# Attention B begun with the first half of the tokens; the second half's expert results added, and its moments taken, inside B's steps

## Chip, cores and metric

One core of a Trainium2 chip. The metric is device time in microseconds (us) for one execution of the whole program; lower is better.

## The reference, cut to what matters

The input `x` is 64 sequences of 64 tokens of width 128, so 4096 tokens, and six blocks are added to it, one after the other:

```python
x = x + _L0_xattn_ref(_layernorm(x, axis=-1), ctx_1024, ...)             # attention A and feed-forward F
x = x + _L0_attn_ref(_layernorm(x, axis=-1), ...)                        # a state-space scan
x = x + _L0_ffn_ref(_layernorm(x, axis=-1), ...)                         # experts U: best 2 of 8
x = x + _L1_xattn_ref(_layernorm(x, axis=-1), ctx_1024, ctx_1024, ...)   # attention B
x = x + _L1_attn_ref(_layernorm(x, axis=-1), ...)                        # attention C
x = x + _L1_ffn_ref(_layernorm(x, axis=-1), ...)                         # experts V: best 1 of 8
```

What matters here is the seam between the third and the fourth. The experts' block gives each token the weighted sum of two expert results. Attention B normalises each token by its own mean and variance, makes queries from it, and keys and values from a context of 128 rows for each sequence, with 16 heads of 8.

## The kernel before

The tokens stay on the chip as `X`, 32 tiles of 128 tokens (two sequences each). The phases follow one another on every engine: attention A, F, the scan, experts U, attention B, attention C, experts V. Each phase has a function for each engine, and an engine's instructions run strictly in the order in which its functions write them; semaphores order the engines against each other. SyncE (SP) issues the large loads, GpSimd (POOL) the indirect stores.

**Experts U** (`experts("U")`). The two results of each token make 64 tiles' worth of rows, and with the padding of 8 experts in each half of the tokens there are 80 tiles of rows, 40 for the first half of the tokens (tiles 0 to 15 of `X`) and 40 for the second. All 80 go through a loop that is written out in full (`in_order`, 82 steps): SP loads the rows of a tile into a ring of 8 buffers (`load`, L1568), each when the store of the tile 8 places earlier has landed; PE turns them (L1665), multiplies up (L1673) and, two steps later, down (L1684); ACT evicts (L1728, L1736); DVE copies the next weights (`take_weights`, L1897, after reading the expert's number into a register), and adds the bias and multiplies by the token's weight (`bias_down`, L1909 and L1913); POOL stores the result rows by token to device memory (L1968).

When the first 40 tiles have been stored, SP gathers their results back, chunk by chunk (`gather`, L1597; a chunk is 4 tiles of `X`, two transfers of 256 KB), and DVE adds them to `X` in its steps 50 to 61 (`add_up`, L1921; `statistics`, L254). For the second half this comes after the loop: SP waits for all stores, gathers chunks 4 to 7, and DVE adds them (two adds of 128x512 a chunk) and takes four statistics a chunk.

**Attention B** (`attention("B")`). Only then does DVE go on: it clears the value tiles `vsb` and `vones` (`clear`, L610 to L614) and takes the moments of all 32 tiles (`moments_vector`: the variance L259 to L269, a square root on ACT in L291, a correction L273 to L279). `norm` (L295) normalises a tile, PE transposes it together with its context `ctxb` (L377, L383), ACT evicts (`turned`, L760), PE projects (L393 to L404), ACT evicts keys and values (L771 to L783), DVE the queries (L640), POOL spreads them by head (L843), DVE casts them (L645). The heads go in two groups: row scores (L443, L452), their row maximum on DVE (L652), column scores (L489, L494, L499), the exponential on ACT (L803), the weighing of values (L531, L538), the division on DVE (L666, L668), the output projection (L548), the residual add and its statistics on DVE (L681, L254).

A step t works on tiles t to t + 3, so each engine's order matters. On PE: column scores of t (first group), transposes of t + 2, row scores of t + 1, output projection of t - 1, column scores of t (second group; they need the exponentials of the first), projections of t + 2, the values. On DVE: row maximum of t + 1, residual of t - 1, normalisation of t + 3, queries of t + 2, second row maximum, division of t. On ACT: exponentials, `turned` of t + 2, exponentials, keys and values of t + 2. The function `steps` writes out the steps -1 to 2 and the last ones and puts the rest into a loop of two steps a turn. SP loads the contexts for two tiles ahead; the first two loads (`sync_first`) come after the gathers:

```python
            def sync(sp):
                if own:
                    return
                if a == "B":
                    sync_first(sp)
                with sp.Fori(0, (TILES - 2) // 2) as i:
                    for p in range(2):
                        sp.wait_ge(Z["tr_done"], base["tr_done"] + 2 * i + p + 1)
                        load(sp, 2 * i + p + 2, p)
```

Of the kernel before, what the change touches and what calls it, by code (L numbers as in the profile page):

```python
# [10 lines left out]
ALU = mybir.AluOpType  # L11
# [37 lines left out]
MASKED = -float(2 ** 100)  # L49
NORMS = ("A", "F0", "F1", "U", "B", "C", "V")  # L50
TOP = 30.0
# [13 lines left out]
def build(nc, src, out):  # L65
    with ExitStack() as ctx:
# [130 lines left out]
        with ExitStack() as w:  # L197
            gxT = sb("gxT", [P, 2, CHUNK], stack=w)
            XN = sb("XN", [P, TILES // GT, 2, GT, XW], stack=w)
            LG = sb("LG", [P, GT, EXPERTS], stack=w)  # L200
            v8 = sb("v8", [P, GT, 8], stack=w)
            i8 = sb("i8", [P, GT, 8], U32, stack=w)
            i8f = sb("i8f", [P, GT, 8], stack=w)
            gd = sb("gd", [P, 2, GT], stack=w)
            ge = sb("ge", [P, 2, GT], stack=w)
            gs = sb("gs", [P, GT], stack=w)
            oh = sb("oh", [P, 2, GT, EXPERTS], stack=w)
            ohs = sb("ohs", [P, 2, 2, GT, EXPERTS], stack=w)
# [12 lines left out]
            tab = sb("tab", [P, MAXT * EXPERTS], stack=w)  # L221
            tab2 = sb("tab2", [P, MAXT, EXPERTS], stack=w)
            eid_f = sb("eid_f", [P, MAXT], stack=w)
            row_f = sb("row_f", [P, MAXT], stack=w)
            eids_i = sb("eids_i", [P, MAXT], U32, stack=w)
            rows_i = sb("rows_i", [P, MAXT], U32, stack=w)
            ends_i = sb("ends_i", [P, BATCHES, EXPERTS], U32, stack=w)
            xin = sb("xin", [P, NIN, XW], stack=w)
            exT = sb("exT", [P, 2, P], stack=w)
            wcur = sb("wcur", [P, NW, DFF + FF], stack=w)  # L230
            hT = sb("hT", [P, NW, FF, P], stack=w)
            ysb = sb("ysb", [P, NYS, D], stack=w)
            yb = sb("yb", [P, 4, 2, YT, D], stack=w)

# [36 lines left out]
        def correct_root(dve, n, rstd_out):  # L271
# [7 lines left out]
            return nc.vector.tensor_tensor(rstd_out, n(1), n(0), ALU.mult)  # L279

        def moments_vector(dve, tag):

# [14 lines left out]

        def steps(eng, step, last):

            head = 3  # L300
            turns = (last - head - 2) // 2
# [15 lines left out]
        LAST = TILES - 1  # L317


        def attention(a):  # L320
# [35 lines left out]
            def sync(sp):  # L356
                if own:
                    return
                if a == "B":
                    sync_first(sp)  # L360
                with sp.Fori(0, (TILES - 2) // 2) as i:
# [255 lines left out]
            def vector(dve):  # L617
                if a != "A":
                    clear(dve)
# [71 lines left out]
                def step(t, p=None):  # L691
# [31 lines left out]
                    if a == "A" and has(t + 2):  # L723
                        nc.vector.tensor_copy(kb[:, parity(t, p), :], keybias[:, bass.ds(BPT * (t + 2), BPT)])
                    dve.drain()
                    if a == "A" and isinstance(t, int) and t == LAST - 1:
                        feed["most_variance"](dve)
                    if a == "A" and isinstance(t, int) and t == LAST:
                        feed["most_moments"](dve)

                if a != "A":
                    moments_vector(dve, a)
# [5 lines left out]
                if a == "A":  # L738
                    nc.vector.tensor_copy(kb[:, 0, :], keybias[:, 0:BPT])
                steps(dve, step, LAST)  # L740
                residual(LAST)
# [5 lines left out]
            def scalar(act):  # L747
                if a != "A":
                    moments_scalar(act, a)
# [57 lines left out]
                def step(t, p=None):  # L807
# [15 lines left out]
                    if has(t + 2):  # L823
                        keys_out(t + 2, p)
                        values_out(t + 2, p)
                    if a == "A" and isinstance(t, int) and t == LAST:
                        moments_scalar(act, "F0")
# [3 lines left out]
                values_out(0)  # L831
                steps(act, step, LAST)

# [669 lines left out]
        def experts(m):  # L1503
# [21 lines left out]
            if m == "V":  # L1525
# [13 lines left out]
            B_T, B_UP, B_DN, B_LG, B_RK = (0, 1), (2, 3, 4, 5), (6, 7), (2, 3), (4, 5)  # L1539

            def in_order(eng, step):
# [8 lines left out]
            def sync(sp):  # L1550
# [49 lines left out]

                def stores_landed(tiles):
                    for p in range(NYS):
                        sp.wait_ge(Z[f"st{p}"], base[f"st{p}"] + 16 * tiles // NYS)

                rows_there(1)
                for j in range(NTB, NT):
                    load(j, j % NIN)
                    if j == GATHER:
                        stores_landed(NTB)
                    if GATHER <= j < GATHER + YC // 2:  # L1610
# [3 lines left out]

                stores_landed(NT)
                for c in range(YC // 2, YC):
# [83 lines left out]
            def scalar(act):  # L1700
# [40 lines left out]
                def step(j, q):  # L1741
                    if inner(j + 1, 0, NT):
                        evacuate(j + 1, (q + 1) % NIN)
                    if inner(j, 0, NT):
                        activate(j, q)

                evacuate(0, 0)
                in_order(act, step)

            def vector(dve):  # L1750
# [164 lines left out]

                def add_up(c, k):

                    x = X[:, c * YT:(c + 1) * YT, :]
                    if k == 0:
                        dve.wait_ge(Z[f"yb_in{c % 4}"], base[f"yb_in{c % 4}"] + 16 * K * (c // 4 + 1))  # L1920
                    last = nc.vector.tensor_tensor(x, x, yb[:, c % 4, k, :, :], ALU.add)  # L1921
                    if k == K - 1:
                        last.then_inc(Z["yb_used"], 1)

                def statistics(c):
                    if K == 2:
                        for t in range(c * YT, (c + 1) * YT):
                            take_stats(X, t)

                def step(j, q):  # L1930
# [5 lines left out]
                    if 0 <= c < YC // 2:  # L1936
                        dve.drain()
                        if part < K:
                            add_up(c, part)
# [12 lines left out]
                dve.drain()  # L1952
# [25 lines left out]

            return dict(sync=sync, tensor=tensor, scalar=scalar, vector=vector, gpsimd=gpsimd)

# [124 lines left out]
        feed["ahead"].update(states)  # L2105
        phases = [attention("A"), feed, states, experts("U"), attention("B"), attention("C"), experts("V")]
        block = ctx.enter_context(nc.Block())
# [144 lines left out]
```

## Time and profile before

| | us |
|---|---|
| median of 3 runs | 1956.24 (1955.26 to 1957.47) |
| profiled execution, its own time | 1957.68 |
| its span, first to last instruction | 1955.9 |
| busy: PE, DVE, ACT, POOL | 1633.7, 1291.8, 976.9, 811.3 |
| mean granted clock of PE | 0.921 |

The profile is one execution as the hardware profiler saw it. A row of an order of time gives the start and duration, the engine, the line of the kernel, the operation with its tiles (out<-in) and shapes, how many instructions are merged, and in brackets the engine's idle time just before with what ended it ("issue": nothing that the profile shows). PEld is PE's weight load, SPq are the transfers that SP issues; the times of SPq are those of issue. A granted clock of 1.00 is 2.4 GHz, one of 0.50 is 1.2 GHz.

### The profile page before, as it was taken

The page shows a single profiled execution, that of the slowest core. Times are in us where ns is not written, and L with a number is a line of the kernel's source. Part 1 is how long each engine was busy: PE and PEld are TensorE (multiplying, and loading weights), DVE is VectorE, ACT ScalarE, POOL GpSimd, SP SyncE. Part 2 cuts the span into 40 slices and gives each one's busy share as a digit, 9 for nine tenths or more (in the row PEclk, how much of TensorE's full clock was granted, in tenths as well). Part 3 has the DMA queues.
Part 4 walks back from the last instruction along what each step waited for, and adds up shares of the span by engine and source line. Part 5 has one row for each costly group of instructions (what it writes and reads, how often), then busy time and mean ns, then how long its engine had stood idle before and what let it go on. Part 6 is the DMA issues. An engine that isn't in the chain of part 4 may idle for free.

```text
span 1955.9 us, 55979 instructions
## 1 busy us (share of the span) xinstructions
PE 1633.7 (84%) x20443; PEld 1088.0 (56%) x20475; DVE 1291.8 (66%) x2784; ACT 976.9 (50%) x2260; POOL 811.3 (41%) x557
## 2 busy tenths in 40 slices
PE   4999997668779878977755999499999879998696
PEld 3777775433333333432244888376666556666586
DVE  5666665849889888989973446455555556666533
ACT  2555556567667676666422555243433333332354
POOL 0111113626777787677636744211111022231563
PEclk9999998888889889989966999699999989998698
DMA  5000030000000000000002332200000300000233
GB/s 141 15 16 13 16 108 2 1 1 1 0 1 1 1 0 1 0 0 1 0 31 67 91 100 57 63 18 13 13 16 13 101 3 0 0 0 2 66 90 109
DMA packets 91586, 57.26 MB, mean 29 GB/s; under 512 B 15880, under 2 KB 85379, under 8 KB 91456
## 3 DMA queue, kind: packets, MB, share of 16 engines
q1 hardware_dynamic: 80128, 40.87, 8.1%
q0 software_dynamic: 7168, 12.71, 2.0%
q10 hardware_dynamic: 4160, 2.10, 0.4%
q8 instruction: 63, 1.03, 0.2%
q14 instruction: 67, 0.55, 0.1%
HBM read 38.71 MB, written 19.01 MB: 30 GB/s over the span
## 4 chain that ended last, share of the span: by engine, by line
PE 62%; issue 10%; DVE 7%; POOL 7%; POOLq 5%; ACT 3%; DMA 3%; SPq 2%; DVEq 2%; ACTq 0%
PE PS L494 7%; PE PS L1215 6%; PE PS L1684 4%; PE PS L531 4%; PE PS L1673 4%; PE PS L499 4%; PE PS L538 3%; PE PS L521 3%; PE PS L1161 2%; PE PS L452 2%; POOL hC L1480 2%; POOL rows_by_expert L1958 2%; PE PS L548 2%; PE PS L395 2%; PE PS L472 2%
## 5 line engine op out<-in xcount | busy, mean ns | idle before, releaser
L843 POOL TENSOR_TENSOR qexp<-qT,mask 128x512 f32<-128x512 f32 (+1 forms) x96 | 127.3, 1326 | 711.6 <-DVE qT L640 449.9
L1480 POOL TENSOR_TENSOR hC<-hs,Cb 128x1024 f32<-128x1024 f32 x128 | 301.8, 2357 | 131.7 <-DVE hs L1402 80.3
L1402 DVE TENSOR_TENSOR_SCAN hs<-dA,PS 128x512 f32<-128x512 f32 x256 | 297.4, 1203 | 1.9 <-POOL hC L1480 1.9
L1215 PE MATMUL PS<-hC,ident 128*128 128x512 f32 x512 | 265.0, 643 | 10.8 <-POOL hC L1480 7.9
L652 DVE TENSOR_REDUCE negm<-PS 128x8 bf16<-128x1024 f32 (+1 forms) x160 | 194.9, 1218 | 57.4 <-PE PS L452 53.2
L803 ACT ACTIVATE pT<-PS 128x512 f32<-128x512 f32 x192 | 107.4, 595 | 163.2 <-PE PS L499 103.0
L1313 ACT ACTIVATE dA<-delta,Aneg 128x504 f32<-128x504 f32 x256 | 167.9, 705 | 28.1 <-DVE delta L1360 27.6
L1395 DVE TENSOR_TENSOR PS<-u,PS 128x512 f32<-128x512 f32 x256 | 163.5, 684 | 13.0 <-PE PS L1227 6.6
L1215 PEld LDWEIGHTS PS<-hC,ident 128*128 128x128 f32 x512 | 102.6, 206 | 121.3 <-issue 100.4
L1684 PE MATMUL PS<-E_W,hT 128*128 x1024 | 141.8, 282 | 13.5 <-issue 11.1
L494 PE MATMUL PS<-qexp,kT 32*128 32x256 f32 x1024 | 144.9, 400 | 3.9 <-ACT pT L800 1.6
L1736 ACT ACTIVATE hT<-PS,wcur 128x128 f32<-128x128 f32 x512 | 145.2, 374 | 2.1 <-PE PS L1673 2.1
L1673 PE MATMUL PS<-exT,wcur 128*128 128x128 f32 x1024 | 141.1, 282 | 5.0 <-DVE wcur L1897 2.5
L1684 PEld LDWEIGHTS PS<-E_W,hT 128*128 128x128 f32 x1024 | 125.0, 192 | 25.9 <-issue 25.4
L800 ACT ACTIVATE pT<-PS,kb 128x256 f32<-128x256 f32 x256 | 100.3, 474 | 71.9 <-PE PS L499 71.9
L1673 PEld LDWEIGHTS PS<-exT,wcur 128*128 128x128 f32 x1024 | 128.7, 197 | 8.2 <-issue 4.4
L1331 ACT ACTIVATE Cb<-PS 128x512 f32<-128x512 f32 x128 | 75.2, 587 | 112.4 <-PE PS L1231 90.8
L1958 POOL DMA_INDIRECT rows_by_expert<-XN,idx_g x96 | 93.8, 977 | 78.6 <-DVE idx_g L1827 49.9
L1728 ACT ACTIVATE exT<-PS 128x128 f32<-128x128 f32 x128 | 35.5, 277 | 159.0 <-PE PS L1665 157.8
L645 DVE CAST qexp<-qexp 128x512 bf16<-128x512 f32 (+1 forms) x96 | 49.5, 516 | 92.8 <-POOL qexp L843 92.8
L1968 POOL DMA_INDIRECT rows_by_token_U<-ysb,xin x80 | 80.4, 1004 | 69.2 <-DVE ysb L1913 58.4
L494 PEld LDWEIGHTS PS<-qexp,kT 32*128 32x128 f32 x1024 | 87.9, 184 | 36.9 <-issue 25.3
(280 smaller groups left out, 3319.1 us busy)
## 6 DMA issues: line engine op xcount, KB each, us to landing
xin<-rows_by_expert SPq DMA_DIRECT2D x128, 65.0 KB
ctxb<-in_ctx SPq DMA_DIRECT2D x64, 128.0 KB, 2.1
E_W<-in_ffn_W SPq DMA_DIRECT2D x32, 256.0 KB, 5.3
yb<-rows_by_token_U SPq DMA_DIRECT2D x16, 256.0 KB, 4.1
rows_by_expert<-zrows SPq DMA_DIRECT2D x32, 65.0 KB
X<-in_x ACTq DMA_DIRECT2D x4, 512.0 KB, 6.7
yb<-rows_by_token_V SPq DMA_DIRECT2D x8, 256.0 KB, 3.3
out<-X SPq DMA_DIRECT2D x8, 256.0 KB, 2.7
```

The costliest lines, as they stand in the source:

```text
L494: nc.tensor.matmul(PS[:, B_ST + i, b * 256:(b + 1) * 256], kT[rows, p, b * CTX:(b + 1) * CTX], qexp[rows, p, b * 256:(b + 1) * 256], start ...
L652: nc.vector.tensor_reduce(m, sc, AX_X, ALU.max, negate=True).then_inc(Z["negm_ready"], 1)
L843: nc.gpsimd.tensor_tensor(qexp[:, p, 0:QN].rearrange("p (b h q) -> p b h q", b=BPT, h=HG), qT[:, p, :].rearrange("p (b q) -> p b q", b=BPT ...
L1215: last = nc.tensor.matmul(PS[:, B_Y[m], :], ident[:], hC[:, n % NX, m, :], start=n == 0, stop=n == DSTATE - 1)
L1313: last = nc.scalar.activation(dA[:, g % NA, m, :, 1:], delta[:, q, m, :].rearrange("p (b q) -> p b q", q=SEQ)[:, :, 1:], ACT.Exp, scale=An ...
L1395: nc.vector.tensor_tensor(PS[:, B_X + m, :], u[:, q, m, :], PS[:, B_B, :], ALU.mult).then_inc(Z["bx_ready"], 1)
L1402: nc.vector.tensor_tensor_scan(hs[:, n % NH, m, :], dA[:, n % NA, m, :, :].rearrange("p b q -> p (b q)"), PS[:, B_X + m, :], 0.0, ALU.mult ...
L1480: nc.gpsimd.tensor_tensor(hC[:, n % NX, :, :], hs[:, n % NH, :, :], Cb[:, n % 2, :].unsqueeze(1).to_broadcast([P, HALVES, CHUNK]), ALU.mul ...
L1673: last = nc.tensor.matmul(PS[:, B_UP[q % NW], f * P:(f + 1) * P], wcur[:, q % NW, f * P:(f + 1) * P], exT[:, q % 2, :], start=True, stop=True)
L1684: last = nc.tensor.matmul(PS[:, B_DN[q % 2], 0:D], hT[:, q % NW, f, :], E_W2[:, bass.ds(e, 1), f, :].rearrange("p a d -> p (a d)"), start= ...
L1736: last = nc.scalar.activation(hT[:, q % NW, f, :], PS[:, B_UP[q % NW], f * P:(f + 1) * P], ACT.Relu if m == "U" else ACT.Gelu, bias=wcur[: ...
L1958: pool.indirect_dma_start(xs, bass.IndirectOffsetOnAxis(idx_g[:, g, c, k:k + 1], 0), XN[:, g, c, k, :], None).then_inc(Z[f"scat{g % 2}"], 16)
```

## The change

Attention B starts when only the first half of `X` is complete. The moments of the first half are taken inside U's steps (variance in DVE's step 62, root in ACT's step 64, correction in DVE's step 66; `clear` in DVE's step 68). SP issues `sync_first` ahead of its wait for all stores. The adds and statistics of the second half become pieces in DVE's steps 0 to 7 of B; the second half's variance, root and correction go into steps 8 (DVE), 9 (ACT) and 10 (DVE), ahead of the normalisation of tile 16 in step 13. ACT waits for all stores before its step -1 of B, as its later tiles lie where the stores read. The buffer `yb` of the gathered results moves in memory so that it lies beside `pT`. DVE and ACT write out B's steps -1 to 12 in place of -1 to 2.

```diff
+            beside_pT = sb("beside_pT", [P, 2192], stack=w)
             yb = sb("yb", [P, 4, 2, YT, D], stack=w)
...
+        def half_variance(dve, ts):
+            variance(dve, lambda k: stats[:, ts, k], lambda k: nt[:, k, ts], mean[:, ts], s("var_ready"))
+
+        def half_root(act, ts, tag):
+            act.wait_ge(s("var_ready"), NORMS.index(tag) + 1)
+            nc.scalar.activation(nt[:, 1, ts], nt[:, 0, ts], ACT.Sqrt).then_inc(s("root_ready"), 1)
+
+        def half_correct(dve, ts, tag):
+            dve.wait_ge(s("root_ready"), NORMS.index(tag) + 1)
+            correct_root(dve, lambda k: nt[:, k, ts], rstd[:, ts])
+            dve.drain()
...
-        def steps(eng, step, last):
-            head = 3
+        def steps(eng, step, last, head=3):
...
+        BODY = YC + 5
+        FIRST, SECOND = slice(0, TB), slice(TB, TILES)
...
             def sync(sp):
                 if own:
                     return
-                if a == "B":
-                    sync_first(sp)
...
             def vector(dve):
-                if a != "A":
+                if own:
                     clear(dve)
...
                     dve.drain()
+                    if a == "B" and isinstance(t, int) and t >= 0:
+                        c, k = divmod(t, 2)
+                        if c < YC // 2:
+                            experts_u["piece"](dve, YC // 2 + c, k)
+                        if t == YC:
+                            half_variance(dve, SECOND)
+                        if t == YC + 2:
+                            half_correct(dve, SECOND, "B1")
...
-                if a != "A":
+                if own:
                     moments_vector(dve, a)
...
-                steps(dve, step, LAST)
+                steps(dve, step, LAST, BODY if a == "B" else 3)
...
             def scalar(act):
-                if a != "A":
+                if own:
                     moments_scalar(act, a)
...
+                    if a == "B" and isinstance(t, int) and t == YC + 1:
+                        half_root(act, SECOND, "B1")
...
-                steps(act, step, LAST)
+                if a == "B":
+                    experts_u["stores_landed"](act)
+                steps(act, step, LAST, BODY if a == "B" else 3)
...
             GATHER = NTB + NIN
+            NORM_AT = GATHER + 2 + (K + 1) * YC // 2
...
+            def piece(dve, c, k):
+                add_up(dve, c, k)
+                dve.drain()
+                if k == K - 1:
+                    statistics(c)
...
-                stores_landed(NT)
+                if m == "U":
+                    phases[4]["sync_first"](sp)
+                stores_landed(sp, NT)
                 for c in range(YC // 2, YC):
                     gather(c)
...
+                    if m == "U" and j == NORM_AT + 2:
+                        half_root(act, FIRST, "B0")
...
+                    if m == "U" and j == NORM_AT:
+                        half_variance(dve, FIRST)
+                    if m == "U" and j == NORM_AT + 4:
+                        half_correct(dve, FIRST, "B0")
+                    if m == "U" and j == NORM_AT + 6:
+                        phases[4]["clear"](dve)
...
-                for c in range(YC // 2, YC):
-                    for k in range(K):
-                        add_up(c, k)
-                        dve.drain()
-                    statistics(c)
+                if m == "V":
+                    for c in range(YC // 2, YC):
+                        piece(dve, c, 0)
                 dve.drain()
```

## Rows read from the trace of the kernel before

**Rows 1.** Busy time in stretches: span, PE, PEld, DVE, ACT, POOL, granted clock, DMA share, GB/s.
```profile
1200.00:1232.96 32.96, 31.41 (x263) 29.65 (x261) 16.10 (x48) 20.74 (x75) 16.60 (x17) 1.00 0.20 54
1232.96:1257.22 24.26, 0.00 (x1) 0.00 (x0) 14.28 (x47) 0.23 (x1) 2.34 (x3) 0.59 0.38 97
1257.22:1268.00 10.78, 8.72 (x44) 6.10 (x44) 2.69 (x6) 2.92 (x11) 1.72 (x2) 0.50 0.08 24
1268.00:1277.00 9.00, 8.94 (x165) 6.15 (x165) 4.29 (x7) 4.54 (x9) 1.39 (x2) 1.00 0.08 20
```
**Rows 2.** The chain that ended last, inside the hole: start, duration, what.
```profile
1241.11 0.69 DVE X L1921
...
1242.66 0.87 DVE stats L254 x4
```
**Rows 3.** DVE in order of time, from the end of U to B's first normalisation.
```profile
1233.48 0.29 DVE L1913 TENSOR_SCALAR ysb<-ysb,xin 128x128 f32<-128x128 f32 x1
...
1251.06 1.87 DVE L610 MEMSET vsb<- 128x2176 f32 x1 [0.56 <-issue]
...
1253.49 0.27 DVE L624 MEMSET rec<- 128x256 f32 x1 [0.16 <-issue]
1253.86 0.22 DVE L259 TENSOR_TENSOR nt<-stats 128x32 f32<-128x32 f32 x1
...
1255.76 0.19 DVE L273 TENSOR_TENSOR nt<-nt 128x32 f32<-128x32 f32 x1 [0.30 <-ACT nt L291]
...
1256.82 0.60 DVE L295 TENSOR_SCALAR xn<-X,mean,rstd 128x128 f32<-128x128 f32 x2
```
**Rows 4.** The transfers that SP issues, in order of time.
```profile
1237.23 5.16 SPq L1597 DMA_DIRECT2D yb<-rows_by_token_U  x8
...
1242.43 64.59 SPq L346 DMA_DIRECT2D ctxb<-in_ctx  x9
```
**Rows 5.** One of the stretches of 1 us (columns as in rows 1), the last with transfers.
```profile
1246.00:1247.00 1.00, 0.00 (x0) 0.00 (x0) 0.93 (x2) 0.00 (x0) 0.00 (x0) 0.50 0.78 213
```
**Rows 6.** PE in order of time: the transposes of tile 2 in B's step 0.
```profile
1269.77 0.28 PE L377 MATMUL PS<-ident,xn 128*128 128x128 f32 x1
```
**Rows 7.** The experts' loop in order of time, DVE and then PE.
```profile
1141.35 0.29 DVE L1909 TENSOR_TENSOR ysb<-PS,b2b 128x128 f32<-128x128 f32 x1 [2.01 <-PE PS L1684]
...
1170.25 0.29 DVE L1909 TENSOR_TENSOR ysb<-PS,b2b 128x128 f32<-128x128 f32 x1 [0.41 <-issue]
...
1171.77 0.43 DVE L1897 COPY wcur<-E_W 128x516 f32 x1
...
1201.20 0.29 DVE L1909 TENSOR_TENSOR ysb<-PS,b2b 128x128 f32<-128x128 f32 x1 [0.41 <-issue]
...
1202.34 0.43 DVE L1897 COPY wcur<-E_W 128x516 f32 x1 [0.48 <-issue]
...
1226.97 0.43 DVE L1897 COPY wcur<-E_W 128x516 f32 x1 [0.49 <-issue]
...
1228.58 1.06 PE L1673 MATMUL PS<-exT,wcur 128*128 128x128 f32 x8
```
**Rows 8.** One step of B in order of time: ACT, DVE and PE.
```profile
1287.70 1.08 ACT L803 ACTIVATE pT<-PS 128x512 f32<-128x512 f32 x2 [1.24 <-PE PS L499]
...
1288.92 1.22 DVE L652 TENSOR_REDUCE negm<-PS 128x8 bf16<-128x1024 f32 x1 [1.28 <-PE PS L452]
1290.24 0.29 DVE L681 TENSOR_TENSOR X<-X,PS 128x128 f32<-128x128 f32 x1
...
1289.23 0.39 PE L489 MATMUL PS<-irep,qkadd 64*128 64x512 bf16 x2
...
1291.07 0.44 PE L393 MATMUL PS<-xT,B_Wq 128*128 128x128 f32 x2
```
**Rows 9.** ACT in order of time, in the phase of the scan.
```profile
436.09 1.28 ACT L892 ACT_TABLE_LOAD   x1
437.38 0.21 ACT L892 ACTIVATE fnt<-fnt 128x8 f32<-128x8 f32 x1
437.61 1.28 ACT L1313 ACT_TABLE_LOAD   x1
```

More of the change, by code:

```diff
@@ L49 @@
 MASKED = -float(2 ** 100)
-NORMS = ("A", "F0", "F1", "U", "B", "C", "V")
+NORMS = ("A", "F0", "F1", "U", "B0", "B1", "C", "V")
 TOP = 30.0
@@ L317, in build @@
         LAST = TILES - 1
+        BODY = YC + 5
+        FIRST, SECOND = slice(0, TB), slice(TB, TILES)
+        experts_u = {}
         def attention(a):
@@ L1538, in experts, with stores_landed, add_up, statistics @@
             GATHER = NTB + NIN
+            NORM_AT = GATHER + 2 + (K + 1) * YC // 2
             B_T, B_UP, B_DN, B_LG, B_RK = (0, 1), (2, 3, 4, 5), (6, 7), (2, 3), (4, 5)
+            def stores_landed(eng, tiles):
+                for p in range(NYS):
+                    eng.wait_ge(Z[f"st{p}"], base[f"st{p}"] + 16 * tiles // NYS)
+            def add_up(dve, c, k):
+                x = X[:, c * YT:(c + 1) * YT, :]
+                if k == 0:
+                    dve.wait_ge(Z[f"yb_in{c % 4}"], base[f"yb_in{c % 4}"] + 16 * K * (c // 4 + 1))
+                last = nc.vector.tensor_tensor(x, x, yb[:, c % 4, k, :, :], ALU.add)
+                if k == K - 1:
+                    last.then_inc(Z["yb_used"], 1)
+            def statistics(c):
+                if K == 2:
+                    for t in range(c * YT, (c + 1) * YT):
+                        take_stats(X, t)
+            def piece(dve, c, k):
+                add_up(dve, c, k)
+                dve.drain()
+                if k == K - 1:
+                    statistics(c)
             def in_order(eng, step):
@@ L1599, in gather @@
                                      ).then_inc(Z[f"yb_in{c % 4}"], 16)
-                def stores_landed(tiles):
-                    for p in range(NYS):
-                        sp.wait_ge(Z[f"st{p}"], base[f"st{p}"] + 16 * tiles // NYS)
                 rows_there(1)
@@ L1608, in sync @@
                     if j == GATHER:
-                        stores_landed(NTB)
+                        stores_landed(sp, NTB)
                     if GATHER <= j < GATHER + YC // 2:
@@ L1914, in bias_down @@
                     last.then_inc(Z["y_ready"], 1)
[L1916 to L1928, printed above, removed]
                 def step(j, q):
@@ L1938, in step @@
                         if part < K:
-                            add_up(c, part)
+                            add_up(dve, c, part)
                         else:
                             statistics(c)
+                    if m == "U" and j == NORM_AT:
[4 more added lines that the diff above has]
+                        phases[4]["clear"](dve)
                 take_weights(0, 0)
@@ L1977, in gpsimd @@
                             scatter(g, k, c)
-            return dict(sync=sync, tensor=tensor, scalar=scalar, vector=vector, gpsimd=gpsimd)
+            return dict(sync=sync, tensor=tensor, scalar=scalar, vector=vector, gpsimd=gpsimd, piece=piece,
+                        stores_landed=lambda eng: stores_landed(eng, NT))
         count = {"loaded": 0, "late": 0}
@@ L2105, in build @@
         feed["ahead"].update(states)
-        phases = [attention("A"), feed, states, experts("U"), attention("B"), attention("C"), experts("V")]
+        experts_u.update(experts("U"))
+        phases = [attention("A"), feed, states, experts_u, attention("B"), attention("C"), experts("V")]
         block = ctx.enter_context(nc.Block())
```

## The prediction

> **What bounds the kernel now.** I read the table of stretches first, then the chain of waits across the longest hole it shows, then each engine there in order of time. Around the seam between the experts' phase U and attention B, TensorE (PE) is full on both sides and does nothing between them [rows 1]: 31.41 us busy of 32.96 at the end of U, 0.00 of the 24.26 us that follow, 8.72 of 10.78 at the half clock (0.50) while B's pipeline fills, 8.94 of 9.00 once B runs. So a microsecond of idle PE at the seam is a microsecond of the kernel, and so is one of stall inside B; VectorE (DVE) and ScalarE (ACT) work in B beside PE.
>
> The hole is one chain. When the last store of expert rows has landed, SyncE (SP) begins at 1237.23 to gather the second half of the tokens [rows 4]; DVE adds from 1241.11 on, in four chunks of two adds and four statistics [rows 2]; then it clears B's value tiles (1251.06 to 1253.49), takes the moments of all 32 tiles (from 1253.86) and normalises the first at 1256.82 [rows 3]; PE follows 0.40 us later, at 1257.22 [rows 1]. Tile 0 needs none of it but its own moments: its tokens are of the first half, which was added up during U.
>
> **The change, part by part.** T0 is the end of PE's last expert matmul, 1232.96 before.
>
> *Removed: PE's wait at the seam.* After the change tile 0 waits only for the end of DVE's last expert step, 1233.48 + 0.29 = 1233.77, a drain (0.16, the idle time ahead of the memset shown), the memset of the reciprocals (0.27) and the way from normalisation to PE (0.40) [rows 3]: PE starts at T0 + 1.64 in place of T0 + 24.26. That is -22.6 us.
>
> *Contexts, moved on SP's queue.* The first two context loads now go ahead of the wait for the stores, beside the last expert tiles; they are there in time for tiles 0 and 1. But the eight gathers (5.16 us of issue) stay, and the loads for tiles 2 and 3 stand behind them where those of tiles 0 and 1 stood (1242.43) [rows 4]. With the same bytes in the queue the DMA engines were busy until about 1246.8 [rows 5], so tile 2's context comes at about T0 + 13.9. Before, PE reached the transposes of tile 2 12.55 us after its first ones (1257.22 to 1269.77 [rows 6]), at the half clock; after, that would be T0 + 14.2 at the half clock, and down to T0 + 9.8 if the short hole keeps the clock full, as 8.72 us of PE work would take 4.36. In the second case PE waits for the context instead. Both come out near T0 + 14: the fill counts as 0, and could give back up to 4.4 if the contexts came early. This load is what is late next, with PE's row scores of tile 1 queued behind it.
>
> *Moved into U's steps 62, 66 and 68, on DVE.* The variance of the first half (1253.86 to 1255.76 less 0.30 of waiting: 1.60 us), its correction (1255.76 to 1256.82: 1.06) and the clear (2.43) [rows 3]; half the columns save little of such short operations. DVE has no cover there: in a step without extra work it goes from the bias to the next weight copy in 1.14 us, of which 0.48 is idle while the expert's number is read; with an add in between the same way takes 1.52 [rows 7]. An add with its drain is 0.78 (1241.11 to 1242.66 is two [rows 2]), so 0.78 of work cost 0.38. The new additions end in a drain or in a short reciprocal, so almost none of the read hides behind them (0.3 in all): 1.60 + 1.06 + 2.43 - 0.3 = 4.8 us more. PE has some slack at the loop's end: the last weight copy ends at 1227.40 and is read at 1228.58 [rows 7], 1.2 us. So U ends 3.6 us later; the ends are 1.0, if PE's own waits for rows hide more, and 4.8. Queued behind DVE are the weight copies for PE and the results that GpSimd (POOL) stores; SP refills the ring of eight input tiles only when a store has landed, and that is a rival.
>
> *Moved into U's step 64, on ACT*: the root with its table load, 1.5 us, or 2.8 with a load behind it, when PE is held back by the variance anyway: 0, at most 1.5.
>
> *ACT's new wait for all stores* stands ahead of its evictions for tile 1. The stores have landed at T0 + 4.3 [rows 4]; ACT comes there only after tile 0's transposes and projections, not before about T0 + 4. I count 0, up to 0.5, with PE's projection of tile 1 behind it. POOL has its last stores ahead of B's first expansion, as before: 0.
>
> *Moved into B's steps 0 to 8 and 10, on DVE.* The wait for the gathers costs 0: the first piece comes after PE has passed the transposes of tile 2, whose context was issued behind them. Each step has a place: DVE idles 1.28 us ahead of the next row maximum [rows 8]. An even step's add needs 0.78 and some 0.1 to start and fits; an odd one also takes four statistics (0.87 [rows 2]), 1.75 in all, 0.47 too long. The maximum (over at 1290.14) would then be over at 1290.6, and PE uses it only behind the projections of 1291.07; the residual add after it, which frees the bank that these projections write, ends at 1290.53 and would at 1291.00. So 0; without that cover 4 x 0.47 and 0.3 for step 8's variance, 2.2 us.
>
> *Moved into B's step 9, on ACT.* The root needs its own function table, and the exponential then its table again. The trace has that triple: a load at 436.09, a root, a load until 437.61 + 1.28 = 438.89, 2.80 us [rows 9]. ACT idles 1.24 us ahead of the exponentials that it delays; they start 1.56 later and, 1.08 long, end at 1290.34 in the step shown, while PE wants them at 1289.23 [rows 8]: 1.1 us of stall, once. The ends are 0 and 2.8. The Trainium skill ("ScalarE: Activation LUTs", section "What ACT_TABLE_LOAD costs") has a dearer rule: 1283 ns for the load and about 1380 ns of drain at every switch. By it the triple takes about 5.5 us, by estimate, and the sum would be 2.7 worse; the rows agree on the 1.28 of the load and show no such drain.
>
> DVE and ACT have 10 more steps written out in place of loop turns. No row prices that; the expert loop is written out over 82 steps and shows no gap in a step but that read, so 0.
>
> *Sum*: -22.6 + 3.6 + 1.1 = -17.9 us. The profiled execution took 1957.68 us (span 1955.9 and 1.8 around it), 1.4 above the median of the runs, 1956.24. I take the sum off the median: **1938.3**.
>
> **The rivals.**
> 1. *The clock falls again.* B's pipeline fills with gaps, then PE waits for tile 2's context; if the clock is at 1.2 GHz after that, B's first full steps run at half of 2.4. After the old hole it was half for the whole 10.78 us of the fill [rows 1]; as much of full work costs 5.4 us: 1943.7. Against it: a first hole of 1.6 us in place of 24. Chance 0.15.
> 2. *The contexts are early* and the clock stays full: 4.4 less, 1933.9. Against it: the DMA engines' busy time. Chance 0.12.
> 3. *A dearer switch of functions.* If each of step 9's two loads held ACT as long again as its own 1.28 us [rows 9], the stall would be 2.6 longer: 1940.9. The triple, without a pause, speaks against it. Chance 0.04. (It is the case that the rule of the Trainium skill describes.)
> 4. *Slower: the experts' ring starves.* The place is steps 62 to 79 of U. If DVE's lateness makes the stores so late that every input tile is late, PE waits in each step and not once. A starved step is in the trace: DVE waited 2.01 us for PE at 1141.35 instead of 0.41 [rows 7], 1.60 more. Eighteen of them, 28.8 us in place of 3.6, give -22.6 + 28.8 + 1.1 = +7.3: 1963.5. It decides from 1.2 us a step on. Against it: late stores go with late reading, and before such steps came one or two at a time. Chance 0.05.
> 5. *The wait only moves*: ACT's wait for the stores or SP's gathers hold the first tiles so long that nothing is gained, 1956. The times above leave room for a few microseconds only. Chance 0.03.
>
> **How the numbers follow.** The forecast has 0.61; its bounds (U late by 1.0 to 4.8, step 9 by 0 to 2.8, pieces up to 2.2) span 1934.6 to 1943.4. With rivals 1 and 2 I give 1933.5 to 1944.5 and leave out rivals 4 and 5 and sums of several bad terms. A change of 0.2%, 3.9 us, is about what a measurement of this kernel can tell from none. Faster by more: 0.61 + 0.15 + 0.12 + 0.04 = 0.92; within it 0.03; slower 0.05.
>
> **What would show it.** In the profile after: a hole of PE between the last expert matmul and B's first transposes of about 1.6 us; U's steps from 62 on longer by three to five microseconds in all, with DVE's weight copies as PE's releaser; PE's transposes of tile 2 waiting for the context if the clock stayed full; two table loads around a root in B's step 9, with one PE stall near 1.1 us; the other steps of B as long as before. I am wrong at the seam if the hole stays above 5 us, in the loop if U grows by over 6, in B if steps 0 to 8 are all longer.

## The result, and the profile after

The changed kernel takes **1944.81 us** (median of 4 runs, 1943.70 to 1946.36), the kernel before on the same chip 1956.86: a ratio of 0.9938, 95% interval 0.992 to 0.9956. It is faster, by 12 us, 0.6%. The forecast was 17.9 us faster, and the time lies 0.3 us above the range. The profiled execution took 1943.7 us (span 1941.8).

The table of stretches, cut as [rows 1] was: the last 32.96 us of U, the seam, the fill up to tile 2's context, B's step 0, step 1 (same columns).

```profile
1205.52:1238.48 32.96, 28.91 (x227) 27.46 (x227) 16.61 (x52) 16.81 (x64) 14.76 (x15) 0.95 0.20 53
1238.48:1240.10 1.62, 0.00 (x2) 0.00 (x1) 1.16 (x5) 0.00 (x0) 1.21 (x2) 1.00 0.01 0
1240.10:1252.54 12.44, 8.48 (x61) 6.02 (x61) 3.98 (x8) 5.24 (x13) 3.06 (x3) 0.86 0.71 190
1252.54:1262.80 10.26, 10.26 (x163) 7.31 (x163) 4.27 (x7) 2.71 (x8) 1.04 (x1) 0.83 0.06 17
1262.80:1272.00 9.20, 9.20 (x169) 6.47 (x167) 6.04 (x12) 3.74 (x10) 1.04 (x1) 1.00 0.05 16
```

The hole of 24.26 us [rows 1] is 1.62 us. But the first row, where PE was busy for 31.41 of 32.96 us at full clock, now has 28.91 at 0.95, and step 0 has 0.83. PE in order of time, of the rows with a wait those that matter here, shows where U lost it and what the fill waits for:

```profile
1200.06 1.13 PE L1720 MATMUL PS<-exT,wcur 128*128 128x128 f32 x8 [1.11 <-issue]
...
1209.56 1.13 PE L1720 MATMUL PS<-exT,wcur 128*128 128x128 f32 x8 [0.66 <-issue]
...
1216.53 1.44 PE L1720 MATMUL PS<-exT,wcur 128*128 128x128 f32 x8 [2.62 <-issue]
...
1240.10 0.33 PE L389 MATMUL PS<-ident,xn 128*128 128x128 f32 x1 [1.62 <-DVE xn L308]
...
1252.54 0.44 PE L395 MATMUL PS<-ident,ctxb 128*128 128x128 f32 x2 [1.79 <-DMA ctxb<-in_ctx]
```

"Issue" stands there as what ended the wait of the up matmuls, but the weight copy that each reads ended just before. DVE in order of time, from the two steps with correction and clear:

```profile
1208.03 0.18 DVE L280 TENSOR_TENSOR rstd<-nt 128x16 f32<-128x16 f32 x1
1209.03 0.43 DVE L1946 COPY wcur<-E_W 128x516 f32 x1 [0.82 <-issue]
...
1212.91 1.87 DVE L622 MEMSET vsb<- 128x2176 f32 x1 [0.40 <-issue]
...
1215.03 0.15 DVE L626 MEMSET vones<- 128x8 f32 x4
1216.00 0.43 DVE L1946 COPY wcur<-E_W 128x516 f32 x1 [0.81 <-issue]
```

These two copies end at 1209.46 and 1216.43, and PE starts 0.10 us behind each. Where the work ahead of a copy ends in a drain, the idle time in which the expert's number is read is 0.82 us, not the 0.48 of [rows 7]. SP's transfers, as in [rows 4]:

```profile
1242.56 5.05 SPq L1646 DMA_DIRECT2D yb<-rows_by_token_U  x8
1247.98 5.58 SPq L360 DMA_DIRECT2D ctxb<-in_ctx  x3
```

And B where the second half's root stands, ACT first, then PE and the clock in stretches, most of 2 us. ACT takes the root at the end of its step 9, so what it holds back are the next exponentials. Below, a step of B is measured on PE, from one tile's transposes to the next tile's; step 0 begins with tile 2's. The one with this stall, from tile 12's (1345.46) to tile 13's (1357.53), is called step 9 here and in the expectations, after the root that causes the stall.

```profile
1343.75 0.45 ACT L803 ACTIVATE vsb<-PS 128x128 f32<-128x128 f32 x2 [2.06 <-PE PS L550]
1344.20 1.28 ACT L287 ACT_TABLE_LOAD   x1
1345.49 0.22 ACT L287 ACTIVATE nt<-nt 128x16 f32<-128x16 f32 x1
1345.73 1.28 ACT L823 ACT_TABLE_LOAD   x1
1347.02 1.08 ACT L823 ACTIVATE pT<-PS 128x512 f32<-128x512 f32 x2
```

```profile
1348.16 0.39 PE L501 MATMUL PS<-irep,qkadd 64*128 64x512 bf16 x2 [1.14 <-ACT pT L823]
```

```profile
1348.00:1350.00 2.00, 1.84 (x18) 1.24 (x19) 0.79 (x3) 0.51 (x3) 0.00 (x0) 1.00 0.00 0
1350.00:1352.00 2.00, 2.00 (x11) 1.68 (x8) 0.00 (x0) 1.06 (x2) 0.00 (x0) 0.58 0.00 0
1352.00:1354.00 2.00, 2.00 (x51) 1.55 (x50) 0.48 (x2) 0.66 (x2) 1.04 (x1) 0.57 0.00 0
1354.00:1362.00 8.00, 7.92 (x117) 5.48 (x115) 5.38 (x12) 3.00 (x7) 0.00 (x0) 1.00 0.06 16
```

The stall is 1.14 us, as forecast. But some 2 us after PE is back the granted clock falls to near 0.5 (1.2 GHz) for most of 4 us, with PE busy throughout, and step 9 takes 12.07 us where the second step before it and the second behind it take 9.28: some 2.8 more, 1.14 of it the stall and the rest the clock.

Four lengths, read the same way from every profiled execution below, hold what the change touches: **U** from the start of its last add (1193.03 before, 1192.82 after) to PE's last expert matmul, the **seam** from there to B's first transposes, the **fill** from these to tile 3's, and **B** from tile 3's to tile 31's.

| us, profiled execution | U | seam | fill | B | sum | against before |
|---|---|---|---|---|---|---|
| before | 39.93 | 24.26 | 21.39 | 257.50 | 343.08 | |
| after | 45.66 | 1.62 | 22.70 | 260.28 | 330.26 | -12.8 |
| the same again (run 5) | 45.01 | 1.71 | 21.01 | 260.25 | 327.98 | -15.1 |
| 1 root covered | 44.99 | 1.75 | 23.16 | 257.46 | 327.36 | -15.7 |
| 2 contexts first | 44.97 | 1.77 | 18.19 | 260.25 | 325.18 | -17.9 |
| 3 clear in the fill | 42.15 | 1.45 | 24.94 | 258.69 | 327.23 | -15.9 |
| 4 moments spread | 45.72 | 1.69 | 22.73 | 258.78 | 328.92 | -14.2 |
| 9 moments at the end | 42.37 | 4.11 | 26.71 | 258.71 | 331.90 | -11.2 |
| 6 all moved | 40.70 | 2.68 | 19.27 | 257.45 | 320.10 | -23.0 |
| 10 all moved, later | 39.94 | 4.07 | 19.26 | 257.53 | 320.80 | -22.3 |

What lies outside these lengths (span less sum) varied from 1607.5 to 1616.3 us between the profiled executions, though no kernel of the table changes anything there. So single executions are compared by this table, and times by medians. The two don't agree closely: the profiled executions of runs 1, 5 and 6 were the fastest of theirs, those of runs 2, 9 and 10 the slowest, and the table has one execution of each.

### The profile page after: what moved, and what is told of

Same layout as the page of the kernel before. It is cut to its first block, busy times and chain, and to the rows that moved or that the text cites. A ratio compares the mean times of both kernels' runs of the same rounds, so it can differ in the third digit from the quotient of the medians.

```text
span 1941.8 us, 55839 instructions
## 1 busy us (share of the span) xinstructions
PE 1635.7 (84%) x20443; PEld 1090.8 (56%) x20475; DVE 1292.0 (67%) x2796; ACT 981.1 (51%) x2263; POOL 811.1 (42%) x557
## 4 chain that ended last, share of the span: by engine, by line
PE 62%; issue 10%; DVE 8%; POOL 6%; POOLq 5%; ACT 3%; DMA 2%; DVEq 2%; SPq 2%; ACTq 0%
PE PS L506 7%; PE PS L1239 6%; PE PS L1731 4%; PE PS L543 4%; PE PS L1720 4%; PE PS L511 4%; PE PS L550 3%; PE PS L533 3%; PE PS L1185 2%; PE PS L464 2%; POOL hC L1504 2%; PE PS L560 2%; PE PS L407 2%; PE PS L484 2%; POOL rows_by_expert L1997 2%
```

## The experiments

Theory 1: the forecast's mechanisms are right, and what is missing are stalls of PE in three places (U's loop, tile 2's context, step 9), each dearer than itself. Its rivals are named in the expectations. All edits are to the changed kernel, if nothing else is said. The ratios of runs 1 to 4 (0.9935 to 0.9945) all lie in the changed kernel's own interval, so by time none of these four edits shows a gain; what each did is read from the trace.

### 1. The root of step 9 between keys and values

```diff
                         keys_out(t + 2, p)
+                        if a == "B" and isinstance(t, int) and t == YC + 1:
+                            half_root(act, SECOND, "B1")
                         values_out(t + 2, p)
-                    if a == "B" and isinstance(t, int) and t == YC + 1:
-                        half_root(act, SECOND, "B1")
```

> The changed kernel, with the second half's root in B's step 9 put ahead of the eviction of the values instead of behind it, where ACT waits 2.06 us for PE anyway. The changed kernel's step 9 took 12.07 us (from 1345.46 to 1357.53) where its neighbours take 9.1 to 9.3. Theory 1 (a stall of PE costs its own time and, behind it, a few us at half clock): no wait of PE for the exponential and no half clock in 1350 to 1354, the step at about 9.3 us, 2.8 us less. Theory 2 (the 1.1 us of the stall are all that this root costs; the rest of the step has another cause, such as DVE's correction or the second half's normalisations): the step at about 10.9 us, 1.1 less.

Measured: 1941.32 us, ratio 0.9942 (0.9923 to 0.9962). B takes 257.46 us, step 9 of it 9.28. ACT in order of time shows why: the first load and the root fill the wait for the values, and only the second load is left in the way.

```profile
1338.95 0.38 ACT L792 ACTIVATE kT<-PS 128x256 bf16<-128x256 f32 x1
1339.35 1.28 ACT L287 ACT_TABLE_LOAD   x1
1340.64 0.21 ACT L287 ACTIVATE nt<-nt 128x16 f32<-128x16 f32 x1
1341.39 0.45 ACT L803 ACTIVATE vsb<-PS 128x128 f32<-128x128 f32 x2 [0.54 <-PE PS L550]
1341.85 1.28 ACT L823 ACT_TABLE_LOAD   x1
```

So the 2.8 us of step 9 are the root's place, as theory 1 had it.

### 2. The contexts of tiles 2 and 3 ahead of the gathers

```diff
                 load(sp, 0)
                 load(sp, 1)
+                if a == "B":
+                    for t in (2, 3):
+                        sp.wait_ge(Z["tr_done"], base["tr_done"] + t - 1)
+                        load(sp, t)
```

(and the loop of `sync` starts at tile 4.)

> The changed kernel, with SP's context loads for tiles 2 and 3 ahead of the eight gathers. Theory 1: PE's wait of 1.79 us for tile 2's context goes, and with it the half clock of about 3.4 us in B's step 0 (granted clock 0.68 and 0.50 in 1254 to 1258): from B's first transposes to those of tile 3 about 19.2 us instead of 22.7, 3.5 less. Theory 2 (the half clock comes from the gaps of the fill, whatever the contexts do): 1.8 less. If the gathers, now later, are late for DVE's first piece, B's step 0 grows instead.

Measured: 1941.66 us, ratio 0.9935 (0.9918 to 0.9952). The fill is 18.19 us in place of 22.70 (19.2 expected), PE doesn't wait for a context, and its clock is 1.00 from 1196 to 1262, even behind the clear's stall in U. The pieces in B's steps don't suffer from the later gathers: steps 1 to 8 take 9.12 to 9.29. Not all of the 4.5 us is the queue position of the two loads: every other execution of the table has a stretch at half the clock within the fill, and this one has none. Runs 6 and 10, with the same order of loads and such a stretch (0.83 over 10.32 us), have fills of 19.27 and 19.26; by them the position is worth 3.4 us against the first execution, 1.7 against run 5.

### 3. The clear behind B's first normalisations

```diff
-                    if m == "U" and j == NORM_AT + 6:
-                        phases[4]["clear"](dve)
...
                 norm(1)
+                if a == "B":
+                    clear(dve)
+                    nc.vector.memset(rec[:], 0.0).then_inc(Z["ones_ready"], 1)
                 dve.drain()
                 spread(0)
```

(ACT's wait for it goes ahead of the first `values_out`.)

> The changed kernel, with the clear of the value tiles moved from DVE's step 68 of U to just behind the normalisation of tile 1, where DVE was idle from 1240.1 to 1243.8, with ACT's wait for it put ahead of the eviction of tile 0's values. Theory 1: in U the wait of PE of 2.62 us and the half clock behind it (0.80, 0.50, 0.85 in 1216 to 1222) go: U ends 3.5 to 4.5 us earlier. Theory 2 (PE's slack at the loop's end hides part of the clear; what is left is paced by DVE's other work): 1.5 to 2.4 us earlier. The fill of B stays as it is: the clear ends ahead of tile 0's queries.

Measured: 1942.23 us, ratio 0.994 (0.9921 to 0.9959). U is 3.5 us shorter than after (2.9 than in run 5), and the stall of 2.62 is gone: the clear alone was 3.0 us between two copies (4.98 in place of 1.98). But the fill, which was expected to stay as it was, is 2.2 longer. Tile 2's context moved up with U's end, though not all the way (14.57 us behind PE's last expert matmul, 14.06 after), and the wait for it is 2.52 us in place of 1.79. Then the clock falls for longer, and what is left of step 0 takes 11.81 us in place of 10.26. The stretches of this kernel about the end of the wait:

```profile
1246.00:1248.00 2.00, 0.17 (x2) 0.00 (x0) 0.41 (x1) 0.95 (x2) 0.00 (x0) 1.00 0.97 250
1248.00:1250.00 2.00, 1.30 (x14) 0.62 (x14) 0.17 (x1) 0.49 (x1) 0.00 (x0) 0.99 0.07 20
1250.00:1252.00 2.00, 2.00 (x10) 1.18 (x8) 1.30 (x2) 0.00 (x0) 0.00 (x0) 0.50 0.24 66
1252.00:1254.00 2.00, 2.00 (x14) 1.85 (x13) 0.00 (x0) 1.09 (x2) 0.00 (x0) 0.50 0.00 0
1254.00:1256.00 2.00, 2.00 (x30) 1.67 (x32) 0.29 (x1) 0.62 (x2) 0.00 (x0) 0.50 0.00 0
```

U and fill together gained 1.3 of the 3.5 us; against run 5 they lost 1.1. Most of what U gave back went into the wait and the clock behind it.

### 4. The first half's moments in single short groups

```diff
-                    if m == "U" and j == NORM_AT:
-                        half_variance(dve, FIRST)
-                    if m == "U" and j == NORM_AT + 4:
-                        half_correct(dve, FIRST, "B0")
+                    if m == "U":
+                        spread_moments(dve, j - NORM_AT, FIRST, "B0")
```

(`spread_moments` does the same operations, one dependent group in each of steps 62 to 65 and 69 to 72, behind a drain each; the root moves to ACT's step 67.)

> The changed kernel, with the first half's variance and correction dealt out one stage to a step (steps 62 to 65 and 69 to 72, the root in ACT's step 67), so that the read of the next expert's number runs beside each stage. The two lumps took DVE 1.5 and 1.2 us beyond a usual step (1197.27 to 1199.53 and 1207.08 to 1209.03, where 0.77 is usual). If the lumps' cost is the read that they leave uncovered: a step grows by about 0.1 us, 0.8 us in all, and U ends about 1.9 us earlier. If short operations cost their own time wherever they stand: 0.3 a step, and nothing is won.

Measured: 1942.36 us, ratio 0.9945 (0.9928 to 0.9961). U is 45.72 us, as long as after. DVE in order of time, a step with a group of one operation, up to the copy behind it:

```profile
1201.58 0.29 DVE L1989 TENSOR_SCALAR ysb<-ysb,xin 128x128 f32<-128x128 f32 x1
1201.96 0.18 DVE L299 TENSOR_TENSOR nt<-nt 128x16 f32<-128x16 f32 x1
1202.74 0.43 DVE L1973 COPY wcur<-E_W 128x516 f32 x1 [0.60 <-issue]
```

Seven of the eight steps with a group take 2.37 to 2.45 us from copy to copy in place of 1.98 (the eighth, with another pause of 0.43, 2.73): about 0.4 each, even where the work is a single operation of 0.18 and a drain. So the lumps were not the fault; short operations cost their time wherever they stand in these steps.

### 5. The changed kernel once more

> The changed kernel once more, unaltered, beside the others of this call. Both theories: ratio to the kernel before 0.993 to 0.995, about 12 us. In its profile U ends 5 to 6 us later than before, step 9 of B has a stall of 1.14 us. Theory 1 (each such stall can be followed by a spell at the half clock, in some executions): whether a spell stands behind the stalls of U, of the context wait and of step 9 differs from that of the first profile in at least one of the three places. Theory 2 (the spells belong to the code): the same places at the half clock as in the first profile, step 9 12.07 us long.

Measured: 1942.37 us (1937.36 to 1944.21, 6 runs), ratio 0.994 (0.9924 to 0.9957). Step 9 has the same spell at half the clock (12.04 us), and so has U behind the clear. Step 0 has none: it takes 9.85 us where it took 12.33 with the longer wait and the spell. The stretches seam, fill to tile 2 and step 0, here with its wait for the context:

```profile
1235.39:1237.10 1.71, 0.01 (x2) 0.01 (x1) 1.22 (x5) 0.00 (x0) 1.29 (x2) 1.00 0.01 0
1237.10:1248.26 11.16, 9.10 (x60) 6.41 (x61) 3.44 (x8) 4.18 (x12) 3.06 (x3) 0.69 0.70 190
1248.26:1258.11 9.85, 8.92 (x166) 6.12 (x164) 4.88 (x8) 3.76 (x10) 1.04 (x1) 1.00 0.16 42
```

But it is not the same wait with another clock behind it. Here the lower clock came earlier and for longer, within the fill (0.69 over 11.16 us, where the first execution has 0.86 over 12.44). PE was slower on its way to the context, which came 14.07 us behind U's end as before, and so waited 0.93 us and not 1.79. There the lower clock cost little, since PE would have waited anyway; behind the wait nothing hides it (from the context on, step 0 takes 8.64 us here and 10.26 in the first execution). Theory 1's variation is there, in one of the three places; the size of the change is confirmed.

### 7 and 8. Four extra roots in the kernel before

The edit is to the kernel before (ACT's steps are written out up to 22 for it):

```diff
                         keys_out(t + 2, p)
                         values_out(t + 2, p)
+                    if a == "B" and isinstance(t, int) and t in (9, 13, 17, 21):
+                        nc.scalar.activation(nt[:, 5, :], nt[:, 1, :], ACT.Sqrt)
```

In run 8 the same two lines stand between `keys_out` and `values_out`.

> The kernel before with an extra square root on ScalarE at the end of B's steps 9, 13, 17 and 21, where the change puts its root; nothing else. Theory 1 (stall and a spell of the half clock behind it): four stalls of TensorE of about 1.1 us and behind some of them a spell of 3 to 4 us at half the clock, each 1.7 dearer; steps 9, 13, 17 and 21 are 10.4 or 12.1 us long in place of 9.3, together +4.4 to +11. Theory 2 (a stall costs itself alone): all four 10.4 us, +4.4 in all.

> The same four extra square roots, but each between keys and values of its step, where ScalarE waits for the projection of the values. Both theories: the table loads are hidden, no step is longer than 9.4 us, the time is that of the kernel before within 0.2%. If the loads themselves cost more than the wait that they fill, steps 9, 13, 17 and 21 are longer by a few tenths.

Measured: bare 1962.52 us, ratio 1.0044 (1.0028 to 1.006); covered 1956.87, ratio 1.0018 (1.0003 to 1.0032). The time from tile 3's to tile 31's transposes is 263.91 bare and 257.36 covered (257.50 before), so the loads themselves cost nothing in B; the covered median is 0.18% up without a step that shows it. Bare, PE's stall is the same to the hundredth each time (two of the four rows with a wait):

```profile
1363.78 0.39 PE L488 MATMUL PS<-irep,qkadd 64*128 64x512 bf16 x2 [1.14 <-ACT pT L802]
...
1401.82 0.39 PE L488 MATMUL PS<-irep,qkadd 64*128 64x512 bf16 x2 [1.14 <-ACT pT L802]
```

but the four steps take 10.48, 12.08, 10.48 and 10.48 us. The stretches behind the first, second and third stall:

```profile
1364.00:1370.00 6.00, 5.92 (x134) 4.29 (x132) 2.29 (x5) 2.15 (x7) 1.04 (x1) 1.00 0.00 0
...
1404.00:1408.00 4.00, 4.00 (x63) 3.09 (x64) 0.72 (x2) 1.38 (x4) 1.04 (x1) 0.58 0.00 0
...
1442.00:1448.00 6.00, 5.92 (x134) 4.35 (x134) 2.47 (x6) 2.19 (x6) 1.04 (x1) 1.00 0.00 0
```

One and the same stall costs 1.2 us or 2.8, within one execution. Theory 2 of run 7 (always 1.2) is out. Over all the profiled executions with a bare root there were ten such stalls (after, runs 2, 3, 4, 5, 9, and four here); behind four of them the clock fell. In the five executions without one (before, runs 1, 6, 8 and 10) it stayed at 1.00 from tile 3's to tile 31's transposes.

### 9. The first half's moments at U's end

```diff
-                    if m == "U" and j == NORM_AT:
+                    if m == "U" and j == NORM_AT + 17:
                         half_variance(dve, FIRST)
-                    if m == "U" and j == NORM_AT + 4:
+                    if m == "U" and j == NORM_AT + 18:
                         half_correct(dve, FIRST, "B0")
```

(the root goes behind ACT's step 79.)

> The changed kernel with one part alone undone: the first half's moments leave U's steps 62, 64 and 66 and go to its end (variance in VectorE's step 79, root on ScalarE behind step 79's activations, correction in VectorE's step 80), where VectorE waits for TensorE's last results. The clear stays in step 68. Theory 1 (VectorE sets the pace of U up to its end, so each added piece costs its full length less the hidden 0.4 us of the number's read): the copies' intervals of 3.48, 2.38 and 3.16 us fall to 2.0 to 2.1, the 4.98 of the clear stays; U ends 2.4 to 3 us earlier than in the changed kernel, 2.7 to 3.3 later than before; the seam is at most 1 us longer (2.7); ratio 0.992 to 0.9935. Theory 2 (the forecast: 1.2 us of slack at the loop's end): U ends only 1.5 to 2 us earlier than in the changed kernel.

Measured: 1941.18 us (1936.35 to 1947.56, 6 runs), ratio 0.9914 (0.9897 to 0.9931). U is 2.6 to 3.3 us shorter than in the two executions of the changed kernel, by theory 1 (2.4 to 3 expected). The seam misses: 4.11 us and not 2.7, as the correction and the last bias stand ahead of the first normalisation. And in the profiled execution the clock stays at half through the whole fill and most of step 0 (stretches: seam, fill to tile 2, step 0):

```profile
1234.92:1239.03 4.11, 0.00 (x1) 0.00 (x0) 2.17 (x11) 0.16 (x1) 1.33 (x2) 0.86 0.01 0
1239.03:1253.10 14.07, 12.01 (x60) 8.13 (x61) 4.25 (x8) 4.34 (x12) 3.05 (x3) 0.50 0.63 168
1253.10:1265.74 12.64, 12.64 (x165) 8.64 (x164) 4.67 (x8) 3.58 (x10) 1.04 (x1) 0.66 0.05 14
```

### 6 and 10. All four moved

Run 6 joins the edits of runs 1, 2 and 3 with the moments at U's end, the variance in step 78. Run 10 is the same with the variance in step 79, as in run 9.

> All four terms that were mis-sized are taken out at once: contexts of tiles 2 and 3 asked for ahead of the gathers, the root of step 9 between keys and values, the clear after the first normalisations in the gap of B's fill, and the first half's variance, root and correction in U's steps 78 to 80, where VectorE waits for TensorE anyway. Theory 1 (the sum of the prediction was right but for stalls of TensorE, those of U's loop, of the context and of step 9, each dearer by the clock): U ends at most 0.6 us later than before, the seam is 1.6 to 2.0 us, the fill to tile 3 is 18 to 19 us, step 9 is 9.3 us; sum about -22.6 + 0.3 - 3.0 = -25 us against the kernel before, ratio 0.986 to 0.989, near 1931. Theory 2 (written-out steps, the pieces in B or the moved buffer cost the missing 6 us throughout): ratio stays near 0.992, 1940, since none of these is touched.

> As the kernel with all four terms moved, but the variance one step later (79 in place of 78), since TensorE's last matmuls there waited 1.43 us for the results of step 79, which VectorE reached late behind the variance. Theory 1: that wait falls below 0.5 us, U ends within 0.3 us of before, the seam is 2.0 to 2.9 us (root and correction now end later); the stretch from the last add to the last transposes of B 0 to 1 us shorter than with the variance in 78 (345.64), ratio 0.990 to 0.992. Rival: the wait comes back inside the seam and the stretch stays at 345.6 within 0.3.

Measured: run 6 1937.89 us (1932.09 to 1942.53, 6 runs), ratio 0.9918 (0.99 to 0.9936); run 10 1936.37 us (1931.37 to 1938.92, 4 runs), ratio 0.9886 (0.9866 to 0.9906). Run 10's seam is as long as run 9's, but the clock behind it is lower for a part of the fill alone (stretches as in run 9):

```profile
1236.54:1240.61 4.07, 0.00 (x1) 0.00 (x0) 2.16 (x10) 0.21 (x1) 1.24 (x2) 1.00 0.01 0
1240.61:1250.93 10.32, 8.20 (x61) 5.94 (x61) 6.08 (x15) 4.18 (x12) 3.05 (x3) 0.83 0.49 141
1250.93:1259.87 8.94, 8.77 (x166) 6.12 (x164) 4.78 (x8) 3.65 (x10) 1.04 (x1) 1.00 0.48 120
```

By the table both are 22 to 23 us below before, with U back at 39.94 and 40.70 and B at 257.5. So nothing that these kernels share with the changed one (the pieces in B, the written-out steps, the moved buffer) costs anything that shows in B, and theory 2 of run 6 is out in the trace. By time it is not: run 6's ratio, 0.9918, is what theory 2 gave, and lies above the 0.986 to 0.989 of theory 1. Its profiled execution is 25.6 us below that of the kernel before, its median 17.5 below; no trace shows where its other executions lose the difference. Of run 6's other numbers, U is 0.77 longer than before (0.6 at most expected), the seam 2.68 us (1.6 to 2.0) and the fill 19.27 (18 to 19).

Run 10's ratio is lower than its own expectation, 0.990 to 0.992. Its seam is 4.07 us, not the 2.0 to 2.9 expected. Its rival comes closer: as much as the 1.43 us that PE no longer waits in U's last steps is back in the seam (1.39 more than in run 6), where the correction and the last bias stand ahead of the first normalisation. (The 345.64 of the expectation counts from the first add in U's steps; counted so, run 10 has 345.22, 0.42 less, between the two.) Run 10 is the fastest kernel here, 20.6 us below the kernel before, and the only one whose interval is clear of the changed kernel's; between runs 6 and 10 the intervals overlap.

## Why the prediction came out as it did

Forecast -17.9 us; measured -12.8 and -15.1 over the four lengths, -12 and -13 in the medians. The hole went as forecast. What failed are three terms of the sum: U's delay (3.6), the fill (0) and step 9 (1.1). By its steps:

1. **The seam: right.** 24.26 to 1.62 us, forecast 1.64, with the releaser named (DVE's normalisation). Nothing took the place of the hole there.
2. **U's steps on DVE: the term that was most wrong**, 3.6 forecast, 5.7 and 5.1 measured (U less 39.93). DVE's last weight copy ends 39.93 us behind the last add in place of 34.37: 5.56, not 4.8. The intervals between copies say where: variance +1.37 (3.49 in place of 2.12), correction +1.17 (3.16 in place of 1.99), clear +3.00. So it is the clear that was sized too low, at 2.43. The clear and the correction end in a drain, and the idle time behind it is 0.82 us where 0.48 was counted [rows 7]. The root on ACT cost nothing that shows, as forecast. And the 1.2 us of slack were hardly to be had: in the first execution the last copy is still read 1.42 us after its end, so none was used, and in run 5 0.76 after it (1230.30 and 1231.06), so some 0.5 was. Run 3 and run 9 each take out one part and get 2.9 to 3.5 and 2.6 to 3.3 back; run 4 shows that dealing the same work out in single groups doesn't help.
3. **The contexts: the arrival right, its price wrong.** They came at T0 + 14.06 (forecast 13.9), PE was ready before and waited 1.79 us, as the prediction said it would with a fuller clock. Counted 0; the fill became 1.3 longer, since step 0 behind the wait ran partly at half the clock (0.83 over 10.26 us). In run 5 the lower clock came ahead of the wait and not behind it, and the fill was 0.4 shorter than before. The 4.4 us for early contexts with a full clock was too high: run 2 has both, and its fill is 3.2 shorter than before.
4. **Step 9: the stall right, what follows it missed.** 1.14 us against 1.1; the step cost 2.8. That this is the upper end of its bounds is luck, as the bound allowed for no clock. Run 1 (cover) and run 7 (the same stall four times) show both parts.
5. **The pieces in B, ACT's wait for the stores, the written-out steps: 0 as forecast.** Steps 1 to 8 take 9.12 to 9.38 us (9.12 to 9.29 before), and B without the 2.8 us of step 9 is as long as before.

So 2.1 us of U, 1.3 of the fill and 1.7 of step 9 are the 5.1 between -17.9 and -12.8. (In run 5, of the 2.8 between -17.9 and -15.1, 1.5 are U's and 1.7 step 9's, and the fill gave 0.4 back.) The common cause of the last two was in the text as rival 1, *the clock falls again*: 0.15, one place, 5.4 us. The place it named was one of them, at 1.3 and not 5.4; that a stall of 1.1 us in a full B could do the same was not weighed at all, and rows of a hole of 24 us were the only ones asked about the clock. Rival 1's time, 1943.7, is near the measured one for this reason only in part, and so by luck: two fifths of the miss are DVE's.

Rival 3, the dearer switch, falls: load, root and load take 2.82 us (1344.20 to 1347.02). The Trainium skill ("ScalarE: Activation LUTs", section "What ACT_TABLE_LOAD costs") gives 1283 ns for the load and some 1380 ns of drain at each switch; the 1.28 us are here, a drain that ACT would wait for is not, and the stall of 1.14 leaves no room for it. Rivals 2, 4 and 5 did not occur.

What stays open: why the clock fell behind some of these stalls and not behind others that the trace can't tell apart; and why the medians gain less than the four lengths in most kernels here (17.5 us for 23.0 in run 6).

## What to carry to other kernels

Work that was moved into steps where the engine already sets the pace cost its full length here, in lumps or spread. Look for the places in which that engine waits: here the end of the loop, the fill, and the wait between keys and values. Moving the three pieces of work there, and two context loads ahead in their queue, took the medians another 4 to 8 us down, of which run 10 alone is clear of the noise. A wait removed at a seam shows the next load that comes late, so move that load together with the work. A stall of TensorE inside a full stretch can cost more than itself: here 1.14 us cost 1.2 or 2.8, by the clock behind it.

## What the hardware showed that was not expected

A stall of 1.14 us, equal in ten places, cost 1.2 us in six and 2.8 in four; in step 9 the lower clock began 1.3 to 2.1 us after TensorE was busy again, not in the stall. Behind the clear's stall in U (2.5 to 2.6 us) the clock fell in five executions of six (in the two of the changed kernel 0.50 in 1218 to 1220 and 1216 to 1218) and stayed at 1.00 in run 2, and there it hardly mattered: U took 44.97 us without the spell, 45.01 and 45.66 with it. VectorE's idle time ahead of a weight copy, in which a register is read, was 0.48 us behind ordinary work and 0.82 behind a drain. One short operation of 0.18 us behind a drain lengthened a VectorE step by 0.4.
